# Moving the elementwise work of the hidden routing blocks from GpSimd to VectorE in an attention and expert layer

### What does this kernel compute?

```
mod = (silu(c) @ wmod).reshape(B, 6, 1, -1)
sa, ca, ga, sb, cb, gb = mod[:, 0], ..., mod[:, 5]      # ga, gb kept at 0.25 or more in size
h = layernorm(x) * (1 + ca) + sa
x = x + ga * attention(h, W_qkv, W_o)                   # softmax over masked scores, 16 heads of 16
h = layernorm(x) * (1 + cb) + sb
probs = sigmoid(h @ router_w.T); topw, sel = top_k(probs, 2); topw /= topw.sum(-1)
y = sum over the two chosen experts e of topw * (relu(h @ W1[e]) ** 2 @ W2[e])
out = x + gb * y
```

### What was edited?

In the attention stage the elementwise steps of a hidden block move from GpSimd's program to VectorE's: the product of contexts and inverse sums, the two residual sums, the modulation and the product by the inverse gate. The modulation is written anew: in place of four passes over 1024 elements, eight passes over 256 with two operations each, the mean and the reciprocal deviation as per-row scalars. `h2_done` now counts four to a block. GpSimd keeps the transfers and the token numbers; `fetch` no longer waits for the stores of the negated maxima, and `send` stands ahead of `store_over`. The places of the steps in the chunk order are new, and `TURN` goes from the unit 34 to 36.

```diff
-TURN = NU - 6
+TURN = NU - 4
...
-INVERT, PROJECT, STATISTICS, DEVIATION, SCALE_ROWS = 64, (56, 60), 69, 73, 80
-TRANSPOSE, ROUTE, PROBABILITY, RANK, SHARE, COUNT = (106, 110), 118, 128, 131, 134, 144
+INVERT, CONTEXT, PROJECT, RESIDUAL, STATISTICS, DEVIATION = 64, 50, (56, 60), (66, 70), 75, 79
+CENTRE, MODULATE, TRANSPOSE, ROUTE, PROBABILITY, RANK = 84, 90, (97, 101), 110, 120, 123
+SHARE, COUNT, OVER = 126, 136, 146
...
                 def fetch(n):
                     cols = slice(n * TB, (n + 1) * TB)
-                    pool.wait_ge(neg_in, 16 * neg_stores(n + BPB))
                     if n:
-                        pool.wait_ge(h2_done, n)
+                        pool.wait_ge(h2_done, TT * n)
...
-                def normalise_contexts(n):
-                    pool.wait_ge(ctx_in, 16 * (2 * KK + 1) * (n + 1))
-                    nc.gpsimd.tensor_tensor(num[:, :, :], num[:, :, :], den[:, :, :], ALU.mult).then_inc(ctx_norm, 1)
...
-                    linked(1, nc.gpsimd.tensor_tensor(wide, xres[:, :, :], mv[:, :, 0:1].to_broadcast(rows), ALU.subtract))
-                    pool.wait_ge(rstd_done, n + 1)
-                    linked(2, nc.gpsimd.tensor_tensor(wide, wide, rstd[:, :].unsqueeze(2).to_broadcast(rows), ALU.mult))
-                    linked(3, nc.gpsimd.tensor_tensor(
-                        wide, wide, keep.mod_rows[:, n // BPB, 1, :].unsqueeze(1).to_broadcast(rows), ALU.mult))
-                    nc.gpsimd.tensor_tensor(row[:, :, 0:D], wide,
-                                            keep.mod_rows[:, n // BPB, 0, :].unsqueeze(1).to_broadcast(rows),
-                                            ALU.add).then_inc(h2_done, 1)
...
                     name_tokens(n)
-                    for half in range(2):
-                        residual(n, half)
-                    modulate(n)
-                    over_gate(n)
+                    send(n)
                     store_over(n)
-                    send(n)
...
+                def normalise_contexts(n):
+                    dve.wait_ge(ctx_in, 16 * (2 * KK + 1) * (n + 1))
+                    nc.vector.tensor_tensor(num[:, :, :], num[:, :, :], den[:, :, :], ALU.mult).then_inc(ctx_norm, 1)
...
+                def residual(n, half):
+                    dve.wait_ge(gated_done, 2 * n + half + 1)
+                    ts = slice(2 * half, 2 * half + 2)
+                    nc.vector.tensor_tensor(xres[:, ts, :], gated[:, ts, :], xres[:, ts, :], ALU.add
+                                            ).then_inc(res_done, 1)
...
+                def centre(n):
+                    dve.wait_ge(o_mm, 2 * (n + 1))
+                    for t in range(TT):
+                        nc.vector.scalar_tensor_tensor(out=centred[:, t, :], in0=xres[:, t, :],
+                                                       scalar=mv[:, t, 0:1], in1=keep.mod_rows[:, n // BPB, 1, :],
+                                                       op0=ALU.subtract, op1=ALU.mult).then_inc(centred_done, 1)
+
+                def modulate(n):
                     dve.wait_ge(rooted, n + 1)
                     nc.vector.reciprocal(rstd[:, :], rstd[:, :]).then_inc(rstd_done, 1)
+                    dve.wait_ge(rstd_done, n + 1)
+                    if n:
+                        dve.wait_ge(sent, 128 * n)
+                    for t in range(TT):
+                        dve.wait_ge(centred_done, TT * n + t + 1)
+                        nc.vector.scalar_tensor_tensor(out=row[:, t, 0:D], in0=centred[:, t, :],
+                                                       scalar=rstd[:, t:t + 1], in1=keep.mod_rows[:, n // BPB, 0, :],
+                                                       op0=ALU.mult, op1=ALU.add).then_inc(h2_done, 1)
+
+                def over_gate(n):
+                    if n == 0:
+                        dve.wait_ge(mod_steps, 2 + 2 * B)
+                    dve.wait_ge(ctx_norm, n + 1)
+                    dve.wait_ge(res_done, 2 * (n + 1))
+                    nc.vector.tensor_tensor(over[:, :, :], xres[:, :, :],
+                                            keep.gate_inv[:, n // BPB, :].unsqueeze(1).to_broadcast([P, TT, D]),
+                                            ALU.mult).then_inc(over_done, 1)
```

More of the change, by code:

```diff
@@ L950, in send @@
                     pool.wait_ge(placed, n + 1)
-                    pool.wait_ge(h2_done, n + 1)
+                    pool.wait_ge(h2_done, TT * (n + 1))
                     pool.wait_ge(token_done, n + 1)
@@ L968, in _ @@
                     fetch(n)
-                    normalise_contexts(n)
                     if n + 1 < HIDDEN_BLOCKS:
@@ L1117, in deviation @@
                     if n:
-                        dve.wait_ge(h2_done, n)
+                        dve.wait_ge(h2_done, TT * n)
                     for t in range(TT):
@@ L1123, in deviation @@
                     nc.vector.tensor_scalar(rstd[:, :], mv[:, :, 1], EPS, None, ALU.add).then_inc(var_done, 1)
-                def scale_rows(n):
+                def centre(n):
[5 more added lines that the diff above has]
+                def modulate(n):
                     dve.wait_ge(rooted, n + 1)
                     nc.vector.reciprocal(rstd[:, :], rstd[:, :]).then_inc(rstd_done, 1)
+                    dve.wait_ge(rstd_done, n + 1)
[14 more added lines that the diff above has]
+                                            ALU.mult).then_inc(over_done, 1)
                 def count(n):
@@ L1150, in _ @@
                         if n >= 0:
+                            if c == CONTEXT:
+                                normalise_contexts(n)
                             if c in PROJECT:
                                 gate_attention(n, PROJECT.index(c))
+                            if c in RESIDUAL:
+                                residual(n, RESIDUAL.index(c))
                             if c == STATISTICS:
@@ L1156, in _ @@
                                 deviation(n)
-                            if c == SCALE_ROWS:
-                                scale_rows(n)
+                            if c == CENTRE:
+                                centre(n)
+                            if c == MODULATE:
+                                modulate(n)
                             if c == PROBABILITY:
@@ L1164, in _ @@
                             if c == SHARE:
-                                if n:
-                                    dve.wait_ge(sent, 128 * n)
                                 choice.share(nc, dve, n, RS, r_steps, row)
@@ L1169, in _ @@
                                 count(n)
+                            if c == OVER:
+                                over_gate(n)
                         if g < NG:
@@ L1223, in transposes @@
                     tile = take("transpose", n + BPB + 1, k)
-                    pe.wait_ge(h2_done, n + 1)
+                    pe.wait_ge(h2_done, TT * (n + 1))
                     for t in range(TT):
```

### Where does the old version spend its time?

One profiled execution on the slowest core, in us unless ns is written; L12 is line 12 of the kernel. 1 busy time (PEld: TensorE's weight loads), 2 busy tenths in 40 slices (PEclk: granted clock), 3 DMA queues, 4 the chain that ended last, 5 costly groups with the idle time before them and its releaser, 6 DMA issues. The chain is left out here.

```text
span 2864.3 us, 49375 instructions
## 1 busy us (share of the span) xinstructions
PE 2575.3 (90%) x16192; PEld 1304.0 (46%) x16192; DVE 2130.7 (74%) x5160; ACT 1730.6 (60%) x3557; POOL 845.6 (30%) x779
## 2 busy tenths in 40 slices
PE   6886999999999999999999999999987669999990
PEld 5771233333333333333333333333322559999990
DVE  6996998888888788787877788778710757777761
ACT  3660167777767666666666667666675247777760
POOL 1224333100022221222212123121231335555553
PEclk8995699999999999999999999999998679999995
DMA  4889778602403133040421404224012545555558
GB/s 140 288 283 267 278 280 300 201 11 73 94 21 105 47 83 108 18 110 28 102 72 55 106 24 102 57 73 99 16 51 71 184 107 91 91 90 91 83 76 249
DMA packets 217600, 331.30 MB, mean 116 GB/s; under 512 B 27024, under 2 KB 157584, under 8 KB 217360
## 3 DMA queue, kind: packets, MB, share of 16 engines
q1 hardware_dynamic: 137728, 170.68, 20.5%
q0 software_dynamic: 58512, 136.67, 18.7%
q10 hardware_dynamic: 21120, 20.97, 2.3%
HBM read 140.23 MB, written 187.20 MB: 114 GB/s over the span
## 5 line engine op out<-in xcount | busy, mean ns | idle before, releaser
L1027 ACT ACTIVATE probs<-ps 128x512 f32<-128x512 f32 (+3 forms) x2560 | 1193.8, 538 | 716.8 <-PE ps L1271 381.8
L1051 DVE TENSOR_REDUCE early<-ps 128x1 f32<-128x512 f32 x1536 | 1009.4, 685 | 140.8 <-PE ps L1193 135.4
L1193 PE MATMUL ps<-kh,qs 96*128 96x512 bf16 (+3 forms) x2560 | 904.3, 371 | 76.8 <-POOL kh L841 25.1
L1267 PE MATMUL ps<-qs,kh 99*128 99x512 bf16 (+3 forms) x2560 | 843.2, 357 | 28.2 <-ACT probs L1027 26.7
L1283 PE MATMUL ps<-probs,vs 128*32 128x512 f32 (+3 forms) x5120 | 613.0, 551 | 0.0
L1047 DVE CUSTOM_DVE_ANT_0 junk<-ps,causal 128x128 bf16<-128x128 f32 (+3 forms) x1024 | 480.5, 484 | 91.0 <-PE ps L1193 86.3
L1193 PEld LDWEIGHTS ps<-kh,qs 96*128 96x128 bf16 x2560 | 251.3, 100 | 623.2 <-DVE early L1051 268.5
L1267 PEld LDWEIGHTS ps<-qs,kh 99*128 99x128 bf16 x2560 | 247.4, 99 | 396.6 <-ACT probs L1027 271.3
L1682 POOL DMA_INDIRECT acc<-y,to x156 | 252.2, 1617 | 115.8 <-ACT y L1737 70.5
L957 POOL DMA_INDIRECT rows_out<-row,place_a x96 | 94.8, 988 | 530.6 <-DVE place_a L699 485.1
L1271 PE MATMUL ps<-ident_b,causal_b 128*128 128x128 bf16 x1024 | 210.9, 220 | 0.0
(11 more groups left out here) (229 smaller groups left out, 3021.0 us busy)
## 6 DMA issues: line engine op xcount, KB each, us to landing
rows_out<-row POOLq DMA_DIRECT2D x129, 544.0 KB, 3.6
xg<-rows_out SPq DMA_DIRECT2D x39, 544.0 KB, 3.8
v_ones<-vt SPq DMA_DIRECT2D x16, 1024.0 KB, 6.3
vs<-v_ones SPq DMA_DIRECT2D x16, 1024.0 KB, 6.7
contexts<-ctx_out SPq DMA_DIRECT2D x64, 256.0 KB
q_parts<-parts SPq DMA_DIRECT2D x32, 384.0 KB, 3.8
k_parts<-parts SPq DMA_DIRECT2D x32, 384.0 KB, 4.6
qs<-q_parts SPq DMA_DIRECT2D x64, 192.0 KB, 3.8
```

Source lines behind the costliest of these rows:

```text
L1027: nc.scalar.activation(probs[u % PB][:, h, q0:TB], bank(s % SB)[:, q0:TB], ACT.Exp, scale=SCALE).then_inc(exp_done, 1)
L1051: nc.vector.tensor_reduce(early[:, h, t, k0 // CW:k0 // CW + 1], tile, AX.X, ALU.max).then_inc(max_done, 1)
L1193: nc.tensor.matmul(tile[:, 0:w], qh[a % HR][0:STACK, t * P:(t + 1) * P], kh[a % HR][0:STACK, k0:k0 + w], start=True, stop=True).then_inc(m ...
L1267: mm = nc.tensor.matmul(bank(s % SB)[:, q0:TB], kh[a % HR][:, kt * P:(kt + 1) * P], qh[a % HR][:, j * TB + q0:(j + 1) * TB], start=True, s ...
```

### What were the times without the change?

| what | value |
| --- | --- |
| time, median of 3 | 2869.17 us (2866.07 to 2870.3) |
| profiled execution, time and span | 2866.07 us, 2864.3 us |
| PE busy | 2575.3 us (90%) |
| DVE busy | 2130.7 us (74%) |
| ACT busy | 1730.6 us (60%) |
| POOL busy | 845.6 us (30%) |
| granted TensorE clock, mean | 0.93 |

### What happened to the run time?

Change in run time: +1.0%.

| what | before | after |
| --- | --- | --- |
| time, median | 2867.92 us (2866.07 to 2870.3, 4 runs) | 2901.12 us (2892.99 to 2905.09, 4 runs) |
| span of the profiled execution | 2864.3 us | 2893.9 us |
| VectorE busy | 2130.7 us | 2201.7 us |
| GpSimd busy | 845.6 us | 652.5 us |

The ratio is 1.0104, 95% interval 1.0081 to 1.0127: about 1% slower, +33 us. Of nine further executions of the changed kernel, the profiled one (2895.7 us) among them, eight took 2887.05 to 2904.54 us, and one in a slow state, at a granted clock of 0.68, took 3461.97 us and is not compared with anything.

The account below looks back on a forecast made before the run. The prediction took TensorE to set the pace in attention, with the moved work nearly all in VectorE's idle time; 12 us stalls, 5 us later turn and 3 us clock summed to 20 us, 2889; it predicted 2888 us, range 2855 to 2922.

Parts of the forecast that it names:

- 12 us of stalls from VectorE's new load: Attention blocks: moved work comes in lumps with TensorE only four PSUM banks ahead; 1 us new stall per block, 12 in all.
- 5 us of a turn that comes too late: Group turns: later stores of negated maxima cost groups with six stores about 1 us, those with three almost nothing; 5 us.
- 3 us of clock: Granted clock in stretches with hidden work: more stalls may drop it in one or two more groups, 3 to 5 us each.
- its sum of 20 us: Whole kernel: stalls 12, later turn 5 and clock 3 add up to 20 us, giving 2889 us.
- the landing time of 2.2 us: Stores at the turn: the last of six issues begins 3.3 us behind the first and lands 2.2 us later, at 1000.4.
- shift the store by two units: At the turn: two units of 3 us move the first negated-maximum store from 988.90 to about 994.9; next group starts before 999.5.
- 7.0 to 7.6 us a block: VectorE, 12 blocks: moved products, residuals and fused passes add this much, about 87 us, nearly all inside idle time.
- the opening step of the prediction: Attention part: TensorE sets the pace; GpSimd's 28 us of 120 has long idle behind it, so removing it shortens nothing by itself.
- 1 us of stall in each block: Hidden blocks: VectorE's lumps between chunks 50 and 90 are estimated to give TensorE 1 us of new stall per block.
- The rival: Attention groups: moved PSUM users keep clock at 1.00, 38 us gained less 17 of stalls, about 2848 us; over 0.2% faster 0.22.

### Why the change made it slower, and what the prediction got right

**The outcome: right direction, time in the range, wrong terms.** The prediction gave 2888 us, range 2855 to 2922, slower with 0.63. Measured were 2901.12 us, a ratio of 1.0104. But it summed small losses (12 us of stalls from VectorE's new load, 5 us of a turn that comes too late, 3 us of clock), and none of them is the cause. With the later turn the kernel gains about 30 us, and with the wait taken out of the fetch as well it loses about 64; the prediction saw neither. That its sum of 20 us comes near the 33 us that are left of these two is luck.

**The main cause: the fetch lost its wait.** The prediction never priced the removal of one wait in `fetch`, by which GpSimd's context fetch followed the stores of the negated maxima. It carried the landing time of 2.2 us over from a kernel in which the fetch waits. Without the wait the fetch goes out some 4 us ahead of the stores, and they land 6.3 us after issue in place of 2.0. With the turn two units later they now land after the next group should have begun: TensorE waits for them behind each of eleven turns, 32 us in all. That is the measured slowdown: in the ten groups between the sixth and the sixteenth turn TensorE idles 33 us more than in the kernel before, and its busy time is 2.5 us less. With that one wait put back into the changed kernel, and nothing else, the time fell from 2901.12 to 2837.34 us, 64 us. Between the two profiled executions the difference is 57.5 us, of which 54.5 lie in these ten groups: 29 us of idle time of TensorE and 25 us of busy time for the same 7552 matmuls, since in the 5 us behind each of the eleven waits the granted clock is 0.50 to 0.66 (0.50 is 1.2 GHz for 2.4), and 1.00 each time with the fetch's wait put back.

The stores are SyncE's and the fetch is GpSimd's, yet the fetch delays the stores: putting the wait back took their landing from 6.3 to 2.1 us with the later turn and from 6.4 to 2.0 with the earlier one. What they share is not shown by an experiment; the DMA engines' busy share was 1.08 in the 5 us in which the stores went out, against 0.08 in the kernel before. The Trainium skill, DMA: Bandwidth & Descriptors, section Issuing engines are not separate DMA queues, says that transfers started by different engines run on the same 16 DMA engines and interleave; the landing times above, 2.0 against 6.3 us, fit that. The Trainium skill, TensorE: Matmul & The Clock Gate, Part 1, What's actually happening, says that the clock follows how busy TensorE has been of late; the stretch at 0.50 right behind 3.01 us of waiting agrees.

**It takes both halves.** With the turn put back to unit 34 and the wait still missing, the stores were as slow (6.4 us), but TensorE waited for them only once, for 0.7 us, and restoring the wait as well changed nothing (2904.87 against 2904.31 us). The missing wait costs only where the later turn has used up the slack: from the first store to the next group's first score there are 11.6 us with the turn at unit 34 and 5.6 with it at 36.

**The later turn: said to cost 5 us, it gave 30.** The step was to shift the store by two units and to charge 1 us to each group with six transfers, which would land that much after the next group's start. In the kernel before with the later turn alone the stores landed after 2.2 us and TensorE waited for them once, 0.4 us, in the hidden groups; the time fell to 2839.47 us. The shift was right, the start was misread: the row at 999.51 from which it was taken is a product of the old group, and the first score of the next one stands at 1000.54. So the estimate gave the stores 4.6 us (999.5 less 994.9) where it should have had 5.6, and 5.5 us is what it reckoned for six transfers (3.3 to the last issue and 2.2 to land): no loss. The gain is the clock's: over ten groups TensorE's busy time fell from 1168.45 to 1133.73 us for the same matmuls, the granted clock from 0.97 to 1.00, while its idle time even rose by 10 us (53.7 to 63.7). It does not come from the stores, for which TensorE never waited in these groups of the kernel before. The constant that sets the turn also sets where the 160 score chunks stand, and with them the steps of the hidden blocks. The kernel before falls to a clock of 0.50 in the middle of a group, 37 us ahead of the stores, where the kernel with the later turn alone stays at 1.00. The prediction treated the later turn as a shift of the stores alone.

**The moved work: said to cost 12 us, it cost none at this turn.** Its size was well read: 7.0 to 7.6 us a block forecast, 7.6 us of durations and 5.8 us of added busy time measured. It lies in VectorE's idle time: the changed kernel with the wait put back takes 2837.34 us and the kernel before with the later turn alone 2839.47, and these two differ in the moved work, its places, the fused passes and the order of send and store. So the opening step of the prediction, that GpSimd's work is off the path and taking it away shortens nothing, held too. At the earlier turn the same work costs 35 us: 2904.31 us against 2869.51. There TensorE's idle time over ten groups is 77.3 us against 53.7, and its busy time 10.4 us more at a clock of 0.96. It is the step "1 us of stall in each block" that fails: TensorE's added idle time went from none at the later turn to 2.4 us a block at the earlier one. So the parts do not add up, and what each is worth depends on the order in which they are taken: at the earlier turn the moved work alone already costs as much as the whole change did.

**The rival was the better half.** The prediction's strongest way to a faster time was that the moved places would keep the clock at 1.00 throughout, for about 2848 us. With the turn at 36 and the stores undisturbed that is what happens, at 2837 to 2839 us. Only it is the edit of the turn that does it, in the kernel before as in the changed one, not the work moved between engines, and the collision ahead of the group's start takes it away again.

**What stays open.** Why the clock stays full with the turn at unit 36 and falls with it at 34 was not settled, nor which of the two things does it that come with the later turn, the transposes' unit or the new places of the chunks. Idle time in sum does not tell: the kernel before idles less (53.7 us) than the one with the later turn alone (63.7 us) and yet has the lower clock. Which idle stretches count, and why the moved work hurts more at the earlier turn, was not tried. Nor was the kernel before run with the later turn and the fetch's wait taken out, so it is open whether the missing wait would cost 64 us without the moved work.

### What carries over to other kernels?

When a change drops a wait between two transfers, ask what that wait kept apart: a small store that the next stage waits for can land three times later beside a bulk load from another engine, and moving its issue later at the same time turns that into a stall. Price every line of a diff, the removed waits too, and not only the work that is moved. Where a kernel is bound by TensorE, read the granted clock group by group: here it was worth nearly as much as all the waiting (25 against 29 us). And look up what else a constant sets: the one that moved the turn also moved 160 chunks of TensorE's work, and its edit gave 30 us in which the stores had no part.

### What did the runs show of the hardware?

- Three or six small stores (64 rows of bf16 each, or fewer) landed 2.0 us after issue when no fetch was ahead of them and 6.3 us (3.5 to 7.7) with five loads issued by GpSimd just ahead.
- A wait of 3.01 us of TensorE was followed by a 5 us stretch with a granted clock of 0.50 and one of 0.87, and waits of 1.67 to 4.3 us each by 5 us at 0.50 to 0.66; in the kernel before, with no wait of TensorE above 1.3 us between 700 and 1900 us, the clock fell all the same: the mean is 0.96 in eight of the ten groups and 1.00 in two.
- The same matmuls took TensorE 1168.45 us of busy time at a mean clock of 0.97 and 1133.73 us at 1.00, and the kernel with 10 us more idle time of TensorE was the faster by 30 us.
- Over 128 x 1024 float32 elements a product took 2.35 us on GpSimd and 1.22 us on VectorE. The Trainium skill, GPSIMD Engine Reference, Key points, puts VectorE at about twice GpSimd's speed in elementwise work, and these rows agree.
- A fused pass with two operations over 128 x 256 took 479 ns on VectorE, a plain product of that size 425 ns: the second operation came with 54 ns.
